# Head of a graph kernel: the order of ScalarE's first copies and of TensorE's first products

## What was changed

High part 1 of x^T (the second 128 features of unit 0) is made by ScalarE ahead of the first half of G's high part, where before it came behind it. VectorE's copy of high part 0 signals a semaphore of its own, `xt_hi0_done`; ScalarE's copy of part 1 adds 2 to `xt_hi_done`, so later counts stay as they were. TensorE waits for both parts, does the two products of G's high part for the first half of y, and then the two of G's low part; before, they alternated and only the third product waited for part 1. The 12 products themselves are the same.

```diff
             def first_y():
                 xh, xl = xt_hi[0], xt_lo[0]
                 pe.wait_ge(g_hi_done, 1)
-                pe.wait_ge(xt_hi_done, 1)
-                part(0, 0, g_hi, xh, start=True)
+                pe.wait_ge(xt_hi0_done, 1)
+                pe.wait_ge(xt_hi_done, 2)
+                for d in range(KT):
+                    part(0, d, g_hi, xh, start=d == 0)
                 pe.wait_ge(g_lo_done, 1)
-                part(0, 0, g_lo, xh)
-                pe.wait_ge(xt_hi_done, 2)
-                part(0, 1, g_hi, xh)
-                part(0, 1, g_lo, xh)
+                for d in range(KT):
+                    part(0, d, g_lo, xh)
                 pe.wait_ge(g_hi_done, 2)
...
             def split_xt0(i):
                 act.wait_ge(raw_in[i // KT], 16)
-                to_hi(xt_piece(xt_hi[0], i), raw_xt(i)).then_inc(xt_hi_done, 1)
+
+                to_hi(xt_piece(xt_hi[0], i), raw_xt(i)).then_inc(xt_hi_done, 2 if i == 1 else 1)
...
+            split_xt0(1)
             split_g(0)
-            act.wait_ge(xt_hi_done, 1)
-            split_xt0(1)
             split_g(1)
             split_xt0(2)
             split_xt0(3)
...
             def xt0_split(i):
-                dve.wait_ge(xt_hi_done, i + 1)
+                if i:
+                    dve.wait_ge(xt_hi_done, i + 1)
+                else:
+                    dve.wait_ge(xt_hi0_done, 1)
...
             dve.wait_ge(raw_in[0], 16)
-            nc.vector.tensor_copy(xt_piece(xt_hi[0], 0), raw_xt(0)).then_inc(xt_hi_done, 1)
+            nc.vector.tensor_copy(xt_piece(xt_hi[0], 0), raw_xt(0)).then_inc(xt_hi0_done, 1)
```

More of the change, by code:

```diff
@@ L160, in build @@
         xt_hi_done = sem("xt_hi_done")
+        xt_hi0_done = sem("xt_hi0_done")
         xt0_lo_done = [sem(f"xt0_lo_done{i}") for i in range(2 * KT)]
```

## The computation

```python
# x: (8, 1024, 256), adj: (1024, 1024), Wq, Wk, Wv: (256, 256), all float32
q = jnp.einsum('bnd,ed->bne', x, Wq)
k = jnp.einsum('bnd,ed->bne', x, Wk)
v = jnp.einsum('bnd,ed->bne', x, Wv)
rel = jnp.einsum('bnd,bmd->bnm', q, k)
rel = adj.T[None, :, :] * rel
rel = rel / jnp.linalg.norm(rel, axis=2, keepdims=True)
y = jnp.einsum('bnm,bmd->bnd', rel, v)
out = _layernorm(x + y, axis=-1)
```

## The kernel as it stood

| | us |
|---|---|
| median of three runs | 450.56 |
| time of the profiled execution | 450.91 |
| its span | 449.6 |
| TensorE (PE) busy in the span | 444.1 (99%) |
| VectorE (DVE) busy | 321.7 (72%) |
| ScalarE (ACT) busy | 237.7 (53%) |
| GpSimd (POOL) busy | 253.5 (56%) |

### One profiled run, no edit

The page is one execution under the profiler, slowest core; times in us unless marked ns, Lnnn a source line. Parts: engine busy times, 40 slices in busy tenths (PEclk is TensorE's granted clock), DMA queues, the critical chain, the costliest instruction groups (busy, mean ns, idle before and its releaser), DMA issues.

```text
span 449.6 us, 7112 instructions
## 1 busy us (share of the span) xinstructions
PE 444.1 (99%) x2048; PEld 370.5 (82%) x2048; DVE 321.7 (72%) x756; ACT 237.7 (53%) x455; POOL 253.5 (56%) x220
## 2 busy tenths in 40 slices
PE   9999999999999999999999999999999999999995
PEld 7888888888888888888888888888888888888885
DVE  4756777777687776867677777776776768676786
ACT  4745446364563735646366464654537445563544
POOL 0684548565484664737547464673737736384443
PEclk9999999999999999999999999999999999999999
DMA  7920103304042030411214112131301313011022
GB/s 278 410 83 1 48 1 110 126 0 141 0 160 77 24 118 9 175 50 47 93 47 140 47 71 69 47 140 47 108 32 60 126 47 138 3 48 47 2 93 94
DMA packets 10675, 37.71 MB, mean 84 GB/s; under 512 B 1184, under 2 KB 1440, under 8 KB 10656
## 3 DMA queue, kind: packets, MB, share of 16 engines
q1 hardware_dynamic: 10512, 37.36, 23.2%
q10 hardware_dynamic: 144, 0.13, 0.1%
HBM read 29.10 MB, written 8.39 MB: 83 GB/s over the span
## 4 chain that ended last, share of the span: by engine, by line
PE 98%; POOL 0%; DVE 0%; POOLq 0%; issue 0%; ACT 0%
PE ring L322 50%; PE zt L322 38%; PE fin L322 10%; POOLq L1158 0%; POOL rstd L859 0%; POOL rstd L755 0%; POOL rstd L856 0%; DVE zt_lo L872 0%; DVE xo L1005 0%; ACT zt_hi L565 0%; DVE xo L997 0%; POOL shift L852 0%; POOL var_eps L848 0%; DVE meanvar L979 0%; DVE var_eps L983 0%
## 5 line engine op out<-in xcount | busy, mean ns | idle before, releaser
L774 POOL TENSOR_TENSOR sqsum<-sqsum,sq 128x512 f32<-128x512 f32 x111 | 144.6, 1302 | 164.2 <-ACT sq L625 164.1
L565 ACT ACTIVATE rel_hi<-ring 128x512 fp32r<-128x512 f32 x128 | 76.5, 598 | 190.4 <-DVE ring L895 190.2
L872 DVE TENSOR_TENSOR rel_lo<-ring,rel_hi 128x512 fp32r<-128x512 f32 x128 | 88.3, 690 | 77.7 <-ACT sq L625 72.5
L895 DVE TENSOR_TENSOR ring<-ring,adj_sb 128x512 f32<-128x512 f32 x128 | 88.6, 692 | 29.9 <-PE ring L322 29.1
L322 PE MATMUL ring<-y_hi,xt_hi 128*128 128x512 f32 x256 | 100.0, 390 | 0.0
L322 PE MATMUL ring<-y_hi,xt_lo 128*128 128x512 f32 x256 | 99.8, 390 | 0.0
L322 PE MATMUL ring<-y_lo,xt_hi 128*128 128x512 f32 x256 | 99.6, 389 | 0.0
L322 PE MATMUL zt<-rel_hi,xn_hi 128*128 128x512 f32 (+1 forms) x256 | 98.9, 386 | 0.0
L322 PE MATMUL zt<-rel_hi,xn_lo 128*128 128x512 f32 (+1 forms) x256 | 98.8, 386 | 0.0
L322 PE MATMUL zt<-rel_lo,xn_hi 128*128 128x512 f32 (+1 forms) x256 | 98.8, 386 | 0.0
L625 ACT ACTIVATE sq<-ring 128x512 f32<-128x512 f32 x112 | 66.4, 593 | 0.0
(11 more groups left out here) (84 smaller groups left out, 494.7 us busy)
## 6 DMA issues: line engine op xcount, KB each, us to landing
raw<-xT SPq DMA_DIRECT2D x16, 512.0 KB, 4.5
xo<-x SPq DMA_DIRECT2D x16, 512.0 KB, 3.3
out<-xo SPq DMA_DIRECT2D x15, 512.0 KB, 2.6
raw<-x SPq DMA_DIRECT2D x14, 512.0 KB, 3.4
adj_sb<-adj SPq DMA_DIRECT2D x8, 512.0 KB, 8.7
wqk_sb<-wqk SPq DMA_DIRECT2D x1, 512.0 KB, 3.7
wv_raw<-wvT SPq DMA_DIRECT2D x1, 256.0 KB, 8.5
out<-xo SPq DMA_DIRECT2D x1, 256.0 KB, 2.0
```

The source lines that it names most:

```text
L565: return nc.scalar.activation(dst, src, ACT.Copy)
L774: nc.gpsimd.tensor_tensor(sqsum[h][:, :], sqsum[h][:, :], sq[(ADDS * h + j - 1) % 2][:, :], ALU.add).then_inc(added, 1)
L872: return nc.vector.tensor_tensor(dst, src, hi.bitcast(F32), ALU.subtract)
L895: nc.vector.tensor_tensor(t, t, adj_sb[:, j, (k % 2) * HALF:(k % 2 + 1) * HALF], ALU.mult).then_inc(masked, 1)
```

## Expected

The prediction took TensorE to bound the kernel, at the head as elsewhere. With no product added or removed, 0.07 us won from 450.56 us gave a forecast of 450.5 us, range 450.2 to 450.85 us.

## Timing with the edit

The edit hardly moved the run time (+0.26%).

The change made the kernel slower. Its median is 452.01 us (451.9 to 452.49, 13 runs), where the kernel before, in runs beside it, has 450.64 us (450.35 to 451.3, 13 runs). The ratio is 1.0026, with a 95% interval of 1.0019 to 1.0034; the two medians alone, 1.37 us apart, would give 1.0030, which the interval holds. The profiled execution went from 450.91 to 452.09 us and its span from 449.6 to 450.8 us. So the two traces differ by 1.2 us, the size of the change in the times, and can be read against each other.

What follows compares the result with a forecast made beforehand.

Steps and rivals of the forecast that it cites:

- The step that failed: At the head, ScalarE starts the x^T copy at about 5.73 us and holds 0.54 to 0.62 us.
- The strongest way to the other side: At y's first product, a wait up to 0.16 us, plus later gaps: 450.9 us, beyond 451.5 if recurring in every unit.
- The gain of 0.07 us: Among y's first products on TensorE, the gap of about 0.07 us before the second, waiting for G's low part, is won.
- A second step: At the head, TensorE is in G's second half until 7.05 us, so y's first product is hardly later, if at all.

## Looking back

### Why the prediction was wrong

The forecast was 450.5 us with a range of 450.2 to 450.85 us, and 0.93 for no difference over 0.2%. The change measured 452.01 us, against 450.64 us of the kernel before, a ratio of 1.0026.

**The main cause.** ScalarE's table load, 1.28 us long, ran at 0.72 us before the change, in idle time. After it, it ran at 5.74 us, behind the wait for x^T and in front of the two copies that y's first product needs. That product started at 7.99 instead of 6.81 us, TensorE stood idle for 1.07 us ahead of it, and the kernel's last product came 1.15 us later. Without the table load in the way the copies would have been ready for a product at 7.99 - 1.28 = 6.71 us, an estimate. G's products ended 0.14 us earlier in this trace than in that of before (6.91 against 7.05 us), so TensorE could have made use of that time; 6.71 is 0.10 us ahead of 6.81, and 1.28 - 0.10 gives the 1.18 us. With the change kept whole but the copy's semaphore counting by 1, the table load was back at 0.72 us and the time at 450.88 us, against 450.75 us of the kernel before (ratio 1.0001, 0.9992 to 1.001). In the kernel before, a table load pushed behind ScalarE's first wait cost as much by itself: 452.12 us (ratio 1.003, 1.0019 to 1.004). And with the change whole, its addition of 2 included, but a small activation without a wait put first on ScalarE, the table load was at 0.72 us and the time at 450.91 us (ratio 1.0006, 0.9997 to 1.0015).

**What moved the table load.** The diff has no line that names it. The copy that now comes first on ScalarE adds 2 to a semaphore where an addition of 1 would have kept the table load early. In the built lists, the wait of such an instruction stands apart in front of it, and the table load, which is put directly in front of the first activation, comes behind that wait. With an addition of 1 the single wait of the first activation belongs to it, and the table load stands ahead of both. The kernel before changed in the same way when only its first copy was made to add 2. Why the build parts the wait from an instruction that adds 2 stays open.

**The step that failed** was "ScalarE, idle until 6.19 us, starts the x^T copy when the load lands, at about 5.73 us". It started at 7.03 us. What did start at 5.74 us was the table load. The forecast has no term for the table load. Its words "idle until 6.19 us" pass over it: ScalarE's copy at 6.19 us had only 4.19 us of idle time ahead of it, back to the end of the table load at 2.00 us. So the load's 1.28 us were put at nothing, as if its place in idle time were fixed. The copy itself was sized rightly: it held ScalarE for 7.57 - 7.03 = 0.54 us, against a forecast of 0.54 to 0.62. All the later times inherited the error: G's high part was to start at 6.27 to 6.35 us and started at 7.57 us.

**The strongest way to the other side** was given as a first product that waits up to 0.16 us for G's high part, and gaps of a few tenths in later units. The place was right (TensorE waited there for that high part) but the reason and the size were not: 1.07 us of idle time, all of it once. No gap recurred: the delay was 1.18 us at y's first product and 1.15 us at the kernel's last.

**The gain of 0.07 us** from the order of the products shows in one trace and is outweighed in another. Counted from the end of G's products to the first product of unit 1 there were 2.65 us before the change, and 2.59 us with the change counting by 1: 0.06 us won, as forecast, as far as single traces with modelled ends show it. With the change behind an early activation there were 2.99 us: 0.34 us lost.

**A second step held only in part**, hidden by the table load: that TensorE is in G's second half until 7.05 us, so that its first y product is "hardly later, if at all". G's products took 2.05 to 2.61 us in the five traces, one of each kernel. Where they took 2.61 us the copies were in time; where they took 2.17 us they ended at 6.65 us, the weight loads waited 0.30 us for G's high part, and y's first product started at 6.76 us. The copies themselves were as forecast there, at 5.80 and 6.34 us. So in that trace the new order made the head depend on ScalarE, because G was done early. In the times, 10 of 24 runs of the kernel before are below 450.7 us and none of 21 runs with the new order and an early table load. The medians of these two kernels are 0.13 and 0.16 us above the kernel before, and their intervals hold 1. With the table load early the time was thus close to the forecast but 0.03 and 0.06 us above its upper end of 450.85 us, and no gain over the kernel before.

The Trainium skill, "ScalarE: Activation LUTs", section "What ACT_TABLE_LOAD costs", gives about 1,283 ns for the table load and about 1,380 ns more for a drain, 2.66 us in all, for every switch to a different set of functions. The load's own time agrees with the 1.28 us of every trace here. The drain is not seen: after the change ScalarE's wait ends at 5.71 us, the table load starts at 5.74 us and the copy at 7.03 us, 0.01 us behind the load's end. So for this first load, with no activation ahead of it, the measured 1.28 us decides.

The Trainium skill, "Trainium Kernel Development and Optimization", section "Key Constraints", says that compute semaphores must increment by 1. An addition of 2 counted as written here: with the change, and in the two experiments that add 2, TensorE's waits for that count were met. What the addition brought was the parted wait, and through it the 1.2 us.

### What to carry to other kernels

Look for the table load in ScalarE's timeline whenever the first instruction of its list changes, and see what it waits for. A table load has no line of its own in the source, so a diff can move it onto the critical path without a word. In this kernel a small activation that waits for nothing, put first, held it in idle time; so did an addition of 1 on the first activation. And an instruction that the trace shows in idle time is not fixed there: before forecasting, ask what put it there and whether the change touches that.

Ask also of a slack whether it is there in every execution. The forecast took TensorE's time in G's products from one trace, 2.58 us, and in the five traces it was 2.05 to 2.61 us.

### What the runs showed that was not expected

- The addition of 2 in itself cost little, as far as two traces show it. With the table loaded early and the wait as an instruction of its own, ScalarE's copy of x^T started at 5.80 us, 0.06 us behind VectorE's copy, which waited for the same load and started at 5.74 us. With an addition of 1 both started at 6.26 us.
- The 16 rows of G's products took 2.05, 2.17, 2.47, 2.58 and 2.61 us in the five traces, with the granted clock at 1.00 in each, so the clock is not the reason, which stays open. The weights of G landed early enough for G's first product at 4.44 to 4.51 us in four traces and at 4.99 us in one. TensorE's list is the same up to there in all five kernels, and each has one trace, so this is most likely a difference between executions. Each of the two can shift the head by up to 0.6 us. Whether that is the whole spread of the kernel before, 450.35 to 451.3 us, stays open, as only one of its executions has a trace. After the change 12 of the 13 runs lie within 451.9 to 452.1 us. Its trace suggests why: the head no longer goes by G's products but by the load of x^T and ScalarE.
